# The value products of a head's last two key tiles move into the next head's first units

### What does this kernel compute?

```
h = _layernorm(x) * (1 + ca) + sa
Q, K, V = heads(h @ Wq.T + bq), heads(h @ Wk.T + bk), heads(h @ Wv.T + bv)
scores = einsum('bhqd,bhkd->bhqk', Q, K) * scale
c2p = take_along_axis(einsum('bhqd,shd->bhqs', Q, pos_key) * scale, clip(k - q + 64, 0, 127))
p2c = take_along_axis(einsum('bhkd,shd->bhks', K, pos_query) * scale, clip(q - k + 64, 0, 127))
probs = softmax(scores + c2p + p2c^T)            # over all 2048 keys of a row
ctx = einsum('bhqk,bhkd->bhqd', probs, V)
x = x + ga * (ctx @ Wo.T + bo)
```

### What does the change do?

In `merged()` the value products of key tiles 14 and 15 of head `hb - 1` become "late" units of the iteration of `hb`: they stand in step 0 at places 2 and 5 among the "a" units. The last head keeps them at its own end. The copy of `at_ctx` to SBUF goes from VectorE, where it stood at the end of the iteration, to ScalarE, at the place of the second late unit. SyncE writes a head's context out at the end of the following iteration. The first writes of a head's near windows and strips into `at_win` wait for the scores of the head two before it in that buffer, and no longer for its value products.

```diff
--- before.py
+++ after.py
@@ -495,12 +495,18 @@
                 return scores[:, (n - RING) // 2, (n - RING) % 2, :]
             return ring[:, n if isinstance(ha, int) and ha == 0 and pos < N_A - 1 else pos % RING, :]
 
+        def none_late(hb):
+            return hb is None or is_first(hb)
+
         def merged(ha, hb):
 
             for s in range(STEPS):
                 step_of = STEP_FIRST if is_first(ha) else STEP_LATER
+                late = [("late", j) for j in (NT - 2, NT - 1)] if s == 0 and not none_late(hb) else []
                 us = [("a", pos) for pos in range(N_A) if step_of[pos] == s and not empty(ha, order_of(ha)[pos])
                       ] if ha is not None else []
+                us[2:2] = late[:1]
+                us[5:5] = late[1:]
                 ks = [("b", 2 * (s - 1)), ("b", 2 * (s - 1) + 1)] if hb is not None and s > 0 else []
                 n = max(len(us), 1)
                 for x in range(n):
@@ -615,8 +621,7 @@
                         shift(ha + 1)
                     sp.wait_ge(m_split, 3 * (ha + 1))
                     send_rows(nc.sync, pa, SPAN)
-                if hb is not None:
-
+                for hb, pb in ([] if none_late(hb) else [(hb - 1, 1 - pb)]) + ([(hb, pb)] if is_last(hb) else []):
                     sp.wait_ge(ctx_kept, hb + 1)
                     for g in range(NB):
                         sp.dma_start(scratch["ctx"][bass.ds(hb, 1), :, g * BANK:(g + 1) * BANK].rearrange("a r t -> (a r) t"),
@@ -822,11 +827,13 @@
                 for kind, n in merged(ha, hb):
                     if kind == "a":
                         unit_a(ha, pa, n)
+                    elif kind == "late":
+                        values_b(hb - 1, 1 - pb, n)
                     else:
                         scores_b(hb, pb, n)
-                        if n % 2 and n > 1:
+                        if n % 2 and n > 1 and (n < N_B - 1 or is_last(hb)):
                             values_b(hb, pb, n // 2 - 1)
-                if hb is not None:
+                if is_last(hb):
                     values_b(hb, pb, NT - 1)
 
             for u in range(N_TAB):
@@ -837,6 +844,14 @@
 
         @block.scalar
         def _(act):
+            def keep_context(hb, pb):
+
+                act.wait_ge(pv, (hb + 1) * NT)
+                if hb > 1:
+
+                    act.wait_ge(ctx_out[pb], (loads_of(hb, pb) - 2) * 8 * NB + 16)
+                nc.scalar.copy(ctx_sb[:, pb, :], ctx_ps[:]).then_inc(ctx_kept, 1)
+
             def keep_table(h, u, out):
 
                 act.wait_ge(tabbed, h * N_TAB + u + 1)
@@ -851,6 +866,10 @@
 
             def run(ha, pa, hb, pb):
                 for kind, n in merged(ha, hb):
+                    if kind == "late":
+                        if n == NT - 1:
+                            keep_context(hb - 1, 1 - pb)
+                        continue
                     if kind == "a":
                         pos, n = n, order_of(ha)[n]
                     if kind == "b":
@@ -869,7 +888,7 @@
                             act.wait_ge(made, 1)
                         if n == N_TAB + N_WIN and not (isinstance(ha, int) and ha < 2):
 
-                            act.wait_ge(pv, (ha - 1) * NT)
+                            act.wait_ge(score, (ha - 1) * N_B)
                         q, first, end = window_tiles(n - N_TAB)
                         nc.scalar.copy(win[:, pa, first:end, SPAN * (q + 1):SPAN * (q + 2)],
                                        bank(ha, pos)[:, 0:SPAN * (end - first)].rearrange("p (i k) -> p i k", k=SPAN)
@@ -878,6 +897,8 @@
 
                     act.wait_ge(m_split, 3 * (ha + 1))
                     send_rows(nc.scalar, pa, 0)
+                if is_last(hb):
+                    keep_context(hb, pb)
 
             iterations(act, run)
 
@@ -906,7 +927,7 @@
                                     dve.wait_ge(made, 1)
                                 if n == N_TAB and not (isinstance(ha, int) and ha < 2):
 
-                                    dve.wait_ge(pv, (ha - 1) * NT)
+                                    dve.wait_ge(score, (ha - 1) * N_B)
                                 banked = bank(ha, pos)[:, 0:SPAN * (end - first)].rearrange("p (i k) -> p i k", k=SPAN)
                                 nc.vector.tensor_tensor(kept, banked, c_win[:, first:end, SPAN * q:SPAN * (q + 1)], ALU.add
                                                         ).then_inc(near_kept, 1)
@@ -936,12 +957,6 @@
                     nc.vector.tensor_tensor(left, left, mpart[:, pa, 1, :], ALU.subtract).then_inc(m_left, 1)
                     dve.wait_ge(m_left, 2 * ha + 2)
                     nc.vector.tensor_copy(mpart[:, pa, 2, :], left).then_inc(m_split, 1)
-                if hb is not None:
-                    dve.wait_ge(pv, (hb + 1) * NT)
-                    if not isinstance(hb, int) or hb > 1:
-
-                        dve.wait_ge(ctx_out[pb], (loads_of(hb, pb) - 2) * 8 * NB + 16)
-                    nc.vector.tensor_copy(ctx_sb[:, pb, :], ctx_ps[:]).then_inc(ctx_kept, 1)
 
             iterations(dve, run)
```

### What does the profiler show before the change?

One profiled execution on the slowest core, in us unless ns is written; L12 is line 12 of the kernel. 1 busy time (PEld: TensorE's weight loads), 2 busy tenths in 40 slices (PEclk: granted clock), 3 DMA queues, 4 the chain that ended last, 5 costly groups with the idle time before them and its releaser, 6 DMA issues. The chain is left out here.

```text
span 1820.8 us, 31236 instructions
## 1 busy us (share of the span) xinstructions
PE 1441.0 (79%) x10665; PEld 757.8 (42%) x10665; DVE 1293.9 (71%) x3592; ACT 1029.0 (57%) x1940; POOL 535.8 (29%) x625
## 2 busy tenths in 40 slices
PE   5465898998998998898898898873566665589996
PEld 3232343343343343343343343222345454467885
DVE  6475777777777777777777777606788998558784
ACT  1111654654654654654654654560487887639996
POOL 2405144244244244244244244132222222101111
PEclk9555988988988988988988988986677877899998
DMA  7798857757758757757757756000789999425443
GB/s 140 219 213 217 214 136 180 192 132 180 194 132 180 194 134 178 194 132 180 193 133 179 194 133 155 3 23 21 319 342 357 367 370 354 185 96 195 180 171 147
DMA packets 182662, 339.48 MB, mean 186 GB/s; under 512 B 20594, under 2 KB 159218, under 8 KB 174338
## 3 DMA queue, kind: packets, MB, share of 16 engines
q1 hardware_dynamic: 171778, 198.62, 43.8%
q0 software_dynamic: 9216, 138.94, 19.6%
q10 hardware_dynamic: 1536, 0.20, 0.1%
HBM read 257.04 MB, written 80.27 MB: 185 GB/s over the span
## 5 line engine op out<-in xcount | busy, mean ns | idle before, releaser
L861 ACT ACTIVATE at_prob<-at_scores 128x1024 f32<-128x1024 f32 x512 | 517.8, 1025 | 450.7 <-PE at_scores L787 449.4
L919 DVE TENSOR_REDUCE at_mx<-at_ring 128x1 f32<-128x416 f32 (+1 forms) x989 | 524.3, 586 | 209.5 <-PE at_ring L757 207.7
L646 POOL TENSOR_SCALAR at_win<-at_win,at_mrow 128x384 f32<-128x384 f32 x256 | 312.8, 1250 | 230.2 <-DVE at_mrow L923 230.2
L816 PE MATMUL at_ctx<-at_prob,at_vh 128*32 128x512 f32 x2048 | 292.9, 647 | 2.2 <-ACT at_prob L861 0.3
L1305 ACT ACTIVATE le_q_prod<-le_q_rows,le_q_hid 128x128 f32<-128x128 f32 x768 | 228.4, 387 | 90.4 <-DVE le_q_hid L1278 89.2
L1274 DVE CUSTOM_DVE_ANT_0 le_q_prod<-le_q_rows,le_q_token 128x128 f32<-128x128 f32 x768 | 214.4, 346 | 17.6 <-DMA le_q_rows<-in_v_leaves,le_q_index 7.3
L1369 PE MATMUL le_q_ps<-ident,le_q_prod 128*128 128x128 f32 x768 | 132.9, 346 | 115.5 <-ACT le_q_prod L1305 115.1
L653 POOL COPY at_ext<-at_ext 128x512 f32<-128x512 f32 x128 | 76.9, 616 | 492.6 <-ACT at_ext L847 492.6
L757 PE MATMUL at_ring<-at_ra,at_qa 57*128 57x416 bf16 (+7 forms) x586 | 178.3, 364 | 40.9 <-DVE at_mx L919 23.8
L757 PE MATMUL at_ring<-at_la,at_qa 57*128 57x416 bf16 (+9 forms) x587 | 153.9, 325 | 34.5 <-DVE at_mx L919 22.6
L1369 PEld LDWEIGHTS le_q_ps<-ident,le_q_prod 128*128 128x128 f32 x768 | 117.9, 181 | 132.9 <-ACT le_q_prod L1305 132.9
(11 more groups left out here) (234 smaller groups left out, 1837.6 us busy)
## 6 DMA issues: line engine op xcount, KB each, us to landing
skew_scratch<-at_ext SPq DMA_DIRECT2D x128, 512.0 KB, 7.2
at_c_win<-skew_scratch SPq DMA_DIRECT2D x64, 512.0 KB, 8.8
at_p_win<-skew_scratch SPq DMA_DIRECT2D x128, 256.0 KB, 8.7
at_la<-k_left_stack SPq DMA_DIRECT2D x32, 240.0 KB
at_lb<-k_left_stack SPq DMA_DIRECT2D x32, 240.0 KB
at_qa<-q_stack SPq DMA_DIRECT2D x32, 228.0 KB
at_qb<-q_stack SPq DMA_DIRECT2D x32, 228.0 KB
at_ra<-k_left_stack SPq DMA_DIRECT2D x32, 192.0 KB
```

Source lines behind the costliest of these rows:

```text
L646: nc.gpsimd.tensor_scalar(near, near, mrow[:, pb, i:i + 1], None, ALU.subtract).then_inc(win_less, 1)
L816: last = nc.tensor.matmul(ctx_ps[32 * g:32 * (g + 1), :], vh[:, pb, j, :], prob[:, (2 * j + half) % 4, b * BANK:(b + 1) * BANK], start=(j ...
L861: nc.scalar.activation(prob[:, n % 4, :], scores[:, n % 2, :, :].rearrange("p b q -> p (b q)"), ACT.Exp, scale=SCALE).then_inc(exped, 1)
L919: nc.vector.reduce_max(mx[:, i, 6 + u:7 + u], bank(ha, pos)[:, 0:far_units(i)[u][0]], AX.X).then_inc(far_max, 1)
```

### What were the times without the change?

| what | value |
|---|---|
| time, median of 3 | 1823.97 us (1823.64 to 1825.15) |
| the profiled execution: time, span | 1822.57 us, 1820.8 us |
| TensorE (matmul) busy | 1441.0 us, 79% of the span |
| VectorE busy | 1293.9 us, 71% |
| ScalarE busy | 1029.0 us, 57% |
| GpSimd busy | 535.8 us, 29% |
| mean granted TensorE clock | 0.839 |
| first and last copy of `at_ctx` to SBUF start at | 228.3 and 1219.8 us, 16 copies |

### What happened to the run time?

Faster: a run takes 2.5% less time than it did.

The kernel with the change takes 1778.37 us (median of 4 runs, 1776.24 to 1782.0) against 1824.56 us for the kernel before in the same rounds: a ratio of 0.9749, 95% interval 0.9729 to 0.9769. It is 46 us faster.

What follows compares the result with a forecast made beforehand. At a head's boundary VectorE was taken as the bound first, then TensorE while the clock is at 0.50. From 1824 us, 17 us (VectorE's path) and 45 us (clock held) were subtracted: 1762 us, range 1732 to 1810.

Steps and rivals of the forecast that it cites:

- a clock that holds: At head boundaries the clock stays at 1.00: 45 us saved besides 17 us from VectorE's path, giving 1762 us; chance 0.65.
- a clock that falls all the same: At head boundaries the clock still falls, so only the 17 us from VectorE's path come: near 1807 us.
- The clock as the larger term: At 15 head boundaries, value products in TensorE's lull save 45 us through the clock, against 17 us from VectorE's path.
- I expect the clock to stay at 1.00: At a head's boundary, 2.26 us of products go where TensorE idles 1.84 of 5 us, leaving it nearly full.
- What a held clock is worth, 3 us a boundary: In the 15 us at 0.50, VectorE's 10.38 us of work need 12.7 or 11.7 us: 2.3 to 3.3 us saved.
- 17 us from the path, 1.16 us at each of 15 boundaries: At a head's end VectorE drops a 0.47 us wait and the 0.69 us copy; the next near sum starts earlier.
- ScalarE takes the copy at no cost: At a head's end the 0.69 us context copy leaves VectorE for ScalarE, idle there (0.00 of 5 us).
- The way to the other side, VectorE running dry behind the late products: Late products delay far units 2.26 us a boundary; 34 us lost, 17 gained: 1841 us; chance of slower 0.05.

### Why was the prediction right or wrong?

The change made the kernel 46 us faster, 1778.4 us; 1762 us had been forecast, in a range of 1732 to 1810 us. That number lies between the two cases that had been worked out, a clock that holds (1762 us) and a clock that falls all the same (1807 us), and neither came about: that 1778 us lies well inside the range is in part luck. The main cause is the place of the value products of a head's last two key tiles. They stood ahead of the next head's first near unit and now fill gaps in which TensorE waited for VectorE. This works in two ways, and both were measured: the next head's first near sum starts 1.6 us earlier (2.17 us behind the head's mark, the start of GpSimd's subtraction of the maxima, in place of 3.80), and TensorE, busier in that lull, spends less time at 1.2 GHz (10 us a head in the mean in place of 17). A head takes 64.85 us and not 68.26: 3.41 us less, and 41 us over the twelve heads in the middle. The profiled executions differ by 40.6 us in all.

How the 3.41 us divide depends on what is taken off first. At equal clock, 17 us low in both kernels, the new order gives 1.3 us (66.94 against 68.26), and the shorter low stretches the other 2.1 us. With eight extra matmuls in the lull of the old order, a head with the clock low for 7 us takes 64.9 us, and one of the new order that has it low for as long 64.1 us: the order gives 0.8 us, and 2.6 us are left for the clock. With extra matmuls that keep the clock at 2.4 GHz throughout, a head takes 64.0 us in the old order and 62.0 us in the new: the order gives 2.0 us (less what the eight matmuls cost that the old order does more there), and 1.4 us are left for the clock. So the order is worth between 0.8 and 2.0 us a head, and the clock between 1.4 and 2.6 us.

**The clock as the larger term: right in kind.** It was said that products in the lull would act on the clock, and bring more than the shorter path. That the clock is the larger of the two is likely (1.4 to 2.6 us against 0.8 to 2.0) and not shown. Eight matmuls of the same form, added to the kernel before in that place with nothing moved and their result thrown away, made it 34 us faster (1791.0 us).

**"I expect the clock to stay at 1.00", with a chance of 0.65: wrong.** This is the step that failed. It fell at every boundary in the middle of the pipeline, to 1.2 GHz, for 7 us in two of three and for 17 us in the third. The sum of TensorE's idle time in one stretch of 5 us (1.84 us) was set against 2.26 us of products, and the place was called nearly full. But the products can only stand where the order puts them. The trace after shows two gaps of 0.86 and 0.87 us that they don't reach, while TensorE waited for a maximum of VectorE's (in front of the fourth far unit and of the last unit of the step behind it), and TensorE was busy only 0.97 and 1.09 of 2 us about them. With three matmuls put into each, the clock stayed at 2.4 GHz in nearly all heads, and the kernel took 1744.8 us.

**What a held clock is worth, 3 us a boundary: too small.** A head of the old order went from 68.26 us to 64.0 us when enough was added for the clock to hold: 4.3 us, in spite of 14 more matmuls. The estimate spread VectorE's 10.38 us of work in 15 us of low clock at a busy share of 0.82 to 0.88. But the low stretch was 17.08 us long and held 12.43 us of VectorE's work, and with the clock held VectorE was busy 11.91 of 13.00 us in that place, a share of 0.92. So 17.08 us become 13.6 us, 3.5 us less; where the other 0.8 us came from stays open. The two errors go opposite ways: 45 us were forecast for a clock that holds, a held clock is worth more than that, and the clock, which held in part only, brought 17 to 31 us (1.4 to 2.6 us in each of twelve heads).

**17 us from the path, 1.16 us at each of 15 boundaries: about right in size (0.8 to 2.0 us measured), for the wrong reason.** It was put down to VectorE's wait for the last product (0.47 us) and the copy (0.69 us). With the copy on ScalarE and the shorter waits alone the time was 1823.1 us, unchanged: VectorE then waited 1.27 us for the first near unit, because TensorE did the 2.26 us of products first. An instruction removed from an engine gained nothing here, because the next input wasn't there. Only the move of the products brings the near unit forward (the near sum then starts 1.6 us earlier, not 1.16); with it, and with the copy put back on VectorE, the kernel still took 1783.0 us.

**ScalarE takes the copy at no cost: right.** It took 0.59 us there, after 3.15 us of idle time. With the copy back on VectorE the time was 5 us longer (1783.0 against 1778.4 us), with intervals that overlap.

**The way to the other side, VectorE running dry behind the late products: didn't happen.** It is busy 4.90 of 5 us in the stretch that starts 2.6 us behind the mark (4.42 before). That is the row of the kernel after for the head at 683.21:

```profile
685.80:690.80 5.00, 3.91 (x49) 1.87 (x45) 4.90 (x10) 0.59 (x1) 5.00 (x5) 0.99 0.16 33
```

On the clock the Trainium skill says, in "TensorE: Matmul & The Clock Gate", Part 1, that "the default state is throttled, and activity releases the throttle", and its table there has two states, 1.2 and 2.4 GHz. The traces agree: in the stretches of the middle heads the granted clock is 0.50 or 1.00, or a mean of the two where it changes, and added matmuls alone raised it. The same page, in Terms, puts the penalty at the throttled time times one half, which would be 8.5 us for 17 us, by its rule an estimate. Measured here it is 4.3 us (68.26 against 64.0 us a head, the latter with 14 matmuls more). VectorE alone had 12.43 us of work in the 17.08 us, so that stretch could hardly shrink by more than the 4.65 us between them.

What stays open is why one head in three still gets 17 us. The work of the three is the same, and the fall comes 7.5, 8.9 and 10.2 us behind the head's mark in turn. The moment at which the clock falls thus shifts against the kernel's own order from head to head. What sets it wasn't tested. Nor does TensorE's load directly ahead tell it: the clock fell after TensorE had been busy 2.35 of 4 us in the kernel before, 2.77 of 4 us after the change, and 3.58 of 4 us in the kernel before with eight extra matmuls.

### What carries over to other kernels?

Where TensorE waits on another engine again and again in every iteration, look at the granted clock behind the lull before counting instructions: work moved from TensorE's busy stretch into such a lull can gain twice, once off the path and once by the clock. Look for the single gaps rather than the sum of idle time, since the order decides which of them the moved work can fill; a few throw-away matmuls in one gap tell in one run what a held clock would be worth. And before an instruction is moved off the bounding engine, check that its next input would be there.

### What did the runs show of the hardware?

Added work made a kernel faster: 14 matmuls a head whose results are overwritten took it from 1823.2 to 1766.0 us, more than the change itself brought, with TensorE busy 58.56 us a head in place of 61.13. In the kernel before, no single idle time of TensorE between the first near sum and the fall was longer than about 0.9 us; the gaps together left it busy 2.35 of the 4 us ahead of the fall. And a pipeline of equal heads settled into a pattern of three unequal ones, 63.51, 64.11 and 66.94 us, with the clock low for 7, 7 and 17 us. Seventeen microseconds of low clock cost 4.3 us and not half of 17, since VectorE had 12.43 us of work in them.
